# A retuned order of work in a kernel of two attention layers and a mixture of experts

## What was changed

Only tables change. Loads 3 and 4 (first and second expert) go from ticks -2 and 4 to -1 and 6, load 5 from 14 to 25, load 6 from 23 to 31, loads 7 to 10 by one to four ticks. The low parts of weights 2 and 11 go from GpSimd to VectorE, that of 12 from VectorE to GpSimd. Warm-up matmuls go from ticks 14 to 21 to ticks 1 to 13 (19 before, 22 after). The first residual goes from tick 22 to 15 on GpSimd, splits, jobs, values and the second norms move by a few ticks, and fewer jobs are emptied late. What is computed stays the same.

```diff
--- before.py
+++ after.py
@@ -78,26 +78,26 @@
 T_START = (14, 22, 30, 41, 58, 66, 75, 84)
 BOTH_HALVES = (0, 1)
 WARM_UP = 20
-WARM_AFTER = {-19: 6, -5: 1, -2: 1, 6: 4, 7: 1, 14: 1, 17: 1, 19: 2, 20: 1, 21: 1}
+WARM_AFTER = {-19: 6, -5: 1, -2: 1, 1: 1, 2: 1, 3: 1, 4: 1, 6: 3, 7: 1, 8: 1, 9: 1, 10: 1, 12: 1, 13: 1, 19: 1}
 S_AT = {start + i: 8 * m + i for m, start in enumerate(S_START) for i in range(HALF)}
 T_AT = {start + i: 8 * m + i for m, start in enumerate(T_START) for i in range(HALF)}
 
 
 
 JOBS_AT = {
-    -19: [("xt", 0)], -6: [("k1", 0)], -4: [("k1", 1)], -3: [("q1", 0), ("q1", 1), ("foldb", 0), ("xt", 1)],
+    -19: [("xt", 0)], -12: [("k1", 0)], -3: [("k1", 1), ("q1", 0), ("q1", 1), ("foldb", 0), ("xt", 1)],
     -2: [("fold", 0)], -1: [("k1", 2), ("k1", 3)], 1: [("v1", 0)], 2: [("q1", 2)], 3: [("q1", 3)], 5: [("v1", 1)],
-    9: [("mt", 0)], 11: [("k2", 0), ("k2", 1)], 17: [("mt", 1)], 25: [("mt", 2)], 27: [("hd", 0)], 29: [("ot", 0)],
-    32: [("hd", 1)], 34: [("mt", 3), ("k2", 2), ("ot", 1)], 36: [("q2", 0)], 37: [("v2", 0)],
-    39: [("k2", 3), ("q2", 1)], 46: [("hd", 2)], 49: [("ot", 2)], 55: [("mt", 4), ("hd", 3)], 56: [("ot", 3)],
-    58: [("q2", 2)], 60: [("q2", 3)], 61: [("v2", 1)], 62: [("mt", 5)], 70: [("hd", 4)], 71: [("mt", 6)],
-    72: [("ot", 4)], 76: [("hd", 5)], 78: [("ot", 5)], 80: [("mt", 7), ("wo", 0)], 87: [("ht", 0), ("hd", 6)],
+    10: [("mt", 0), ("k2", 0)], 11: [("k2", 1)], 17: [("mt", 1)], 25: [("mt", 2)], 28: [("hd", 0)], 29: [("ot", 0)],
+    32: [("hd", 1)], 33: [("k2", 2)], 34: [("mt", 3), ("ot", 1)], 36: [("q2", 0), ("v2", 0)],
+    40: [("q2", 1), ("k2", 3)], 46: [("hd", 2)], 49: [("ot", 2)], 55: [("mt", 4), ("hd", 3)], 56: [("ot", 3)],
+    58: [("q2", 2)], 59: [("q2", 3)], 61: [("v2", 1)], 62: [("mt", 5)], 70: [("hd", 4)], 72: [("ot", 4), ("mt", 6)],
+    76: [("hd", 5)], 78: [("ot", 5)], 80: [("mt", 7), ("wo", 0)], 87: [("ht", 0), ("hd", 6)],
     90: [("w1", 0), ("ot", 6)], 91: [("gate", 0), ("w1", 1)],
     92: [("w1", 2), ("gt", 0), ("w2", 0), ("w1", 3), ("w2", 1), ("w1", 4), ("hd", 7), ("w2", 2), ("ot", 7),
          ("w2", 3)],
     93: [("w1", 5), ("wt", 0), ("wo", 1)], 95: [("bw", 0)], 96: [("w1", 6)],
-    97: [("w2", 4), ("w1", 7), ("w2", 5), ("ht", 1), ("w2", 6), ("w2", 7), ("gate", 1), ("w1", 8), ("gt", 1), ("w1", 9),
-         ("w1", 10), ("w2", 8), ("w1", 11), ("wt", 1), ("w2", 9)],
+    97: [("w2", 4), ("w1", 7), ("w2", 5), ("ht", 1), ("w2", 6), ("w2", 7), ("gate", 1), ("w1", 8), ("gt", 1),
+         ("w1", 9), ("w1", 10), ("w2", 8), ("w1", 11), ("wt", 1), ("w2", 9)],
     98: [("bw", 1)],
     99: [("w1", 12), ("w2", 10), ("w1", 13), ("w2", 11), ("w1", 14), ("w2", 12), ("w1", 15), ("w2", 13)],
     100: [("w2", 14)], 101: [("w2", 15)],
@@ -105,7 +105,7 @@
 JOBS = [(t, name, number) for t in sorted(JOBS_AT) for name, number in JOBS_AT[t]]
 
 VALUES_AT = {
-    23: [0, 1], 30: [2, 3], 35: [4], 42: [5], 48: [6], 52: [7], 64: [8], 68: [9], 74: [10, 11], 83: [12], 85: [13],
+    23: [0, 1], 30: [2, 3], 35: [4], 41: [5], 48: [6], 52: [7], 63: [8], 68: [9], 74: [10, 11], 82: [12], 85: [13],
     88: [14], 92: [15],
 }
 
@@ -113,26 +113,25 @@
 WEIGHTS = [("att", n) for n in (WQ1, WK1, WV1, WK2, WV2, WO2)] + [(m, e) for e in range(E) for m in ("up", "down")]
 ATT_PAIRS = 3
 EARLY_SPLITS = 2
-POOL_SPLITS = {2, 3, 5, 6, 7, 9, 11, 18, 19}
+POOL_SPLITS = {3, 5, 6, 7, 9, 12, 18, 19}
 LOWS_LATER = 1
 SPLITS_AT = {
-    -19: [2], -1: [3], 8: [4, 5], 9: [6, 7], 15: [8, 9], 20: [10], 21: [11], 27: [12], 29: [13], 32: [14], 36: [15],
-    37: [16], 43: [17], 48: [18], 58: [19], 60: [20], 66: [21],
+    -19: [2], -1: [3], 8: [4, 5, 6, 7], 15: [8, 9], 20: [10], 21: [11], 27: [12], 28: [13], 29: [14], 36: [15],
+    37: [16, 17], 48: [18], 57: [19], 60: [20], 67: [21],
 }
-LOADS_AT = {-2: [3], 4: [4], 14: [5], 23: [6], 31: [7], 32: [8], 39: [9], 43: [10]}
-
-LN1_STATS, LN1_NORM = -6, -2
-CTX_SPLIT = (2, 3)
-CTX_LOAD, GATE_SPLIT, B2_REST = -2, 10, 10
-FOLDED_BIAS = 10
-KEYS_FILL = (32, 48)
-RESIDUAL = (22, 31)
-LN2_VAR, LN2_NORM = (82, 95), (83, 97)
+LOADS_AT = {-1: [3], 6: [4], 25: [5], 31: [6], 32: [7], 33: [8], 40: [9], 47: [10]}
+
+LN1_STATS, LN1_NORM = -7, -2
+CTX_SPLIT = (0, 5)
+CTX_LOAD, GATE_SPLIT, B2_REST = -1, 11, 13
+FOLDED_BIAS = 7
+KEYS_FILL = (33, 49)
+RESIDUAL = (15, 31)
+LN2_VAR, LN2_NORM = (84, 96), (84, 96)
 
 LATE = {
-    ("bw", 0), ("bw", 1), ("foldb", 0), ("hd", 2), ("hd", 6), ("k1", 0), ("k1", 3), ("k2", 0), ("k2", 1), ("mt", 3),
-    ("ot", 2), ("ot", 4), ("ot", 6), ("q1", 1), ("q1", 2), ("q2", 3), ("v1", 0), ("v1", 1), ("v2", 0), ("w2", 9),
-    ("w2", 13), ("wo", 0), ("xt", 1),
+    ("bw", 0), ("bw", 1), ("foldb", 0), ("k2", 0), ("mt", 3), ("ot", 2), ("ot", 4), ("ot", 7), ("q1", 2), ("v1", 0),
+    ("w2", 9), ("w2", 13), ("wo", 0), ("xt", 1),
 }
 FREE_TICK = max(S_AT) + 1
 TICKS = range(min(JOBS_AT), max(JOBS_AT) + 2)
```

## The computation

```python
x = x + xattn(layernorm(x), ctx, ctx)   # below
x = x + ffn(layernorm(x))
# xattn: h = mha(x, x, x, ..1, causal); out = mha(h, ctx, ctx, ..2)
# mha, 16 heads of 16, S = D = 256:
q = xq @ Wq + bq; k = xk @ Wk + bk; v = xv @ Wv + bv       # by head
w = softmax(q k^T * 0.25)                                  # lower triangle if causal
out = (w v) @ Wo + bo
# ffn, 8 experts of 256 x 256, the two best of each token:
scores = x @ W_gate + b_gate
y_e = relu(x @ W1[e] + b1[e]) @ W2[e] + b2[e]
out = sum over the top 2 of scores[e] * y_e
```

## The kernel as it stood

| | |
|---|---|
| time, median of 3 | 161.4 us (160.91 to 161.76) |
| the profiled execution | 161.39 us, spans of the cores 156.7 to 159.7 us |
| busy share: TensorE, VectorE, ScalarE, GpSimd | 92%, 68%, 58%, 44% |
| chain that ended last | TensorE 54%, VectorE 16%, DMA 7%, issue 6%, ScalarE 6%, GpSimd 5% |

### Profiler output for the unedited kernel

The page is one execution under the profiler, slowest core; times in us unless marked ns, Lnnn a source line. Parts: engine busy times, 40 slices in busy tenths (PEclk is TensorE's granted clock), DMA queues, the critical chain, the costliest instruction groups (busy, mean ns, idle before and its releaser), DMA issues.

```text
span 159.7 us, 3414 instructions; the slowest of 8 cores (156.7 to 159.7 us)
## 1 busy us (share of the span) xinstructions
PE 146.9 (92%) x1227; PEld 128.2 (80%) x1227; DVE 108.2 (68%) x327; ACT 92.7 (58%) x186; POOL 70.1 (44%) x88
## 2 busy tenths in 40 slices
PE   6959869888999999979999999999999999999992
PEld 5739668676877887758968775789999999989991
DVE  4466438989979857997898756314855965972444
ACT  7464233456767887736696666786343534736430
POOL 8686954686795942531200001034433430843410
PEclk9999999999999999999999999999999999999998
DMA  3893889965405637651410000000000001000001
GB/s 86 199 297 104 254 258 309 268 213 140 145 15 168 189 116 254 194 165 44 150 54 0 2 4 4 0 0 4 0 0 4 2 0 66 0 4 0 4 0 66
DMA packets 15340, 15.10 MB, mean 95 GB/s; under 512 B 1787, under 2 KB 14427, under 8 KB 15323
## 3 DMA queue, kind: packets, MB, share of 16 engines
q1 hardware_dynamic: 14811, 14.03, 30.3%
q10 hardware_dynamic: 512, 0.85, 1.6%
HBM read 7.98 MB, written 0.52 MB: 53 GB/s over the span
## 4 chain that ended last, share of the span: by engine, by line
PE 54%; DVE 16%; DMA 7%; issue 6%; ACT 6%; POOL 5%; SPq 2%; ACTq 1%; POOLq 1%; DVEq 0%
PE g_bank L899 15%; PE s_bank L1068 8%; PE o_bank L1102 8%; PE t_bank L1081 7%; PE s_bank L899 6%; DMA prob<-in_watt 4%; PE g_bank L909 3%; DMA stack_k<-w_down 3%; DVE mx L716 3%; POOL prob L525 2%; SPq L366 2%; DVE s_bank L723 2%; POOL staging_q L530 2%; DVE sums L813 1%; DVE s_bank L720 1%
## 5 line engine op out<-in xcount | busy, mean ns | idle before, releaser
L556 ACT ACTIVATE prob<-t_bank 128x384 f32<-128x384 f32 (+1 forms) x64 | 32.4, 543 | 12.5 <-PE t_bank L1081 9.4
L1068 PE MATMUL s_bank<-stack_k,stack_q 128*128 128x256 f32 x128 | 28.7, 311 | 3.3 <-DVE mx L723 1.6
L1068 PEld LDWEIGHTS s_bank<-stack_k,stack_q 128*128 128x128 f32 x128 | 19.6, 189 | 9.5 <-DVE mx L723 3.3
L1081 PE MATMUL t_bank<-stack_q,stack_k 128*128 128x256 f32 x128 | 26.1, 292 | 0.0
L716 DVE TENSOR_REDUCE mx<-s_bank 128x2 f32<-128x512 f32 x32 | 20.9, 686 | 2.2 <-PE s_bank L1068 2.0
L530 POOL TENSOR_TENSOR staging_q<-raw_own,staging_q 128x512 fp32r<-128x512 f32 x10 | 12.9, 1292 | 18.7 <-ACT staging_q L632 18.6
L1081 PEld LDWEIGHTS t_bank<-stack_q,stack_k 128*128 128x128 f32 x128 | 19.2, 189 | 2.0 <-ACT prob L556 1.4
L525 POOL TENSOR_SCALAR_AFFINE_SELECT prob<-prob 128x256 f32<-128x256 f32 x32 | 14.0, 453 | 10.9 <-ACT prob L556 10.8
L899 PE MATMUL g_bank<-act_t,w_up 128*128 128x256 f32 x132 | 17.6, 284 | 0.0
L899 PEld LDWEIGHTS g_bank<-act_t,w_up 128*128 128x128 f32 x132 | 16.5, 191 | 0.4 <-issue 0.4
L723 DVE CUSTOM_DVE_ANT_0 s_bank<-s_bank,cst 128x256 f32<-128x256 f32 x32 | 14.9, 465 | 0.0
(11 more groups left out here) (156 smaller groups left out, 284.4 us busy)
## 6 DMA issues: line engine op xcount, KB each, us to landing
stack_k<-w_down SPq DMA_DIRECT2D x24, 128.0 KB, 2.7
sums<-in_w SPq DMA_DIRECT2D x4, 512.0 KB, 3.5
raw_own<-in_w SPq DMA_DIRECT2D x4, 512.0 KB, 3.9
prob<-in_watt SPq DMA_DIRECT2D x3, 512.0 KB, 7.0
stack_q<-staging_q SPq DMA_DIRECT2D x12, 128.0 KB, 2.1
stack_q<-staging_q ACTq DMA_DIRECT2D x3, 256.0 KB, 4.5
stack_q<-staging_q SPq DMA_DIRECT2D x3, 256.0 KB, 4.6
x_in<-in_x SPq DMA_DIRECT2D x2, 256.0 KB, 4.5
```

The costliest lines, as they stand in the source:

```text
L556: nc.scalar.activation(prob[:, h % HALF, low:], t_bank[n % 2][:, low:], ACT.Exp, scale=HD ** -0.5) \
L1068: return nc.tensor.matmul(s_bank[g % 2][:, c * S:(c + 1) * S], stack_q[q][:, at(h), c * P:(c + 1) * P], stack_k[q][:, at(h), h % 2, :], st ...
L1081: return nc.tensor.matmul(t_bank[n % 2][:, col:col + S], stack_k[u % B][:, at(h), h % 2, c * P:(c + 1) * P], stack_q[u % B][:, at(h), :], ...
```

## A guess before measuring

TensorE has no gap in the experts' part, which the diff leaves alone, so only work ahead, above all the first layer's attention, could move the end: -0.6 - 0.6 + 0.4 = -0.8 us, giving 160.6 us, range 159.3 to 162.2.

## Timing with the edit

The kernel now needs 3.3% more time.

The changed kernel takes 166.99 us (166.26 to 167.26) against 161.46 us for the kernel before, a ratio of 1.0327 with a 95% interval of 1.0283 to 1.0372. It is 3.3% slower; the medians lie 5.5 us apart.

The account below looks back on a forecast made before the run.

Parts of the forecast that it names:

- The load ticks move nothing.: SyncE's transfers: program order stays the same and loads go out when their buffer's former splits are done; worth 0.0 us.
- 0.6 us gained between 39 and 46 us: First layer's attention: four warm-up matmuls go (0.9 us), VectorE takes weights 11's low part in idle time; 0.6 us kept.
- 0.6 us gained between 23 and 39 us: Ticks 1 to 13, VectorE the limit: added warm-up matmuls beside waiting TensorE, key products split, casts earlier; 0.6 of 1.07 us idle.
- 0.4 us lost behind weights 12 on GpSimd: Just before the masks at 50.04 us: low part takes 1.29 us on GpSimd, 0.69 on VectorE; +0.4 us on the chain.
- The strongest way to the other side,: First masks: GpSimd's residual and weights delay masks and values products about a microsecond twice, warm-ups hold scores; 162.4 us; slower 0.17.

## Looking back

### Why the prediction was wrong

The forecast was 160.6 us, from two gains of 0.6 us and one loss of 0.4 us; the time was 166.99 us.

The main cause is a wait between VectorE and GpSimd that the sum had no term for. In the changed kernel GpSimd does the first residual at tick 15, and on the stalled cores its residual, masks and a weight's low part follow one another without a gap. VectorE's subtraction for the second expert's up weights asks in the middle of that, and on five of eight cores it lasts 4.1 us instead of 0.69 us: it is done 0.55 us after GpSimd's last instruction of the run. The row maxima wait behind it, TensorE waits 3.41 us for them, and in or behind that wait its granted clock falls to half (0.50). With the residual alone put back to tick 22 that instruction took 0.69 us on all cores, and the ratio fell from 1.0327 to 1.0075. With that subtraction moved to GpSimd and the residual left at tick 15, the ratio was 1.0112. The residual's place alone does not make the stall: moved to tick 15 in the kernel before, it left the time as it was (1.0001).

Step by step:

- *The load ticks move nothing.* Right in its ground: SyncE's list of transfers is the same, item by item, in both kernels. No run put these ticks back alone, so the 0.0 us itself is not measured.
- *0.6 us gained between 39 and 46 us, from four warm-up matmuls less and VectorE's idle time.* The failing step is that VectorE's low parts cost 0.69 us wherever they stand, and that the residual's move had no term in the sum. I added up the busy time of each engine as though an instruction's duration belonged to it alone. With the residual put back to tick 22, which takes the stall away, the stretch from the first shifted scores to the first products with the values is 7.28 us instead of 8.07 us. But the stretch ahead of it is 0.9 us longer, so that from the first scores to those products nothing was gained: 21.6 us instead of 21.0 us in the median.
- *0.6 us gained between 23 and 39 us.* Wrong in sign: first scores to first shifted scores took 13.85 us instead of 12.95 us. TensorE did not have the time there that I gave to the added warm-up matmuls; with the old warm-up ticks put back it was 13.59 us, so they make about a quarter of a microsecond of it. The rest was not isolated.
- *0.4 us lost behind weights 12 on GpSimd.* The stretch from the first products with the values to the second layer's first query product did lose about 0.6 us (13.73 us instead of 13.16 us with the residual put back). But with weights 12 back on VectorE as well it stayed at 13.80 us, and there the core that was read waits 0.43 us for the first heads' rows, whose transpose had moved by a tick. With that transpose back instead it stayed at 13.74 us. So weights 12 alone is not the loss; what is stays open.
- *The strongest way to the other side,* GpSimd's residual delaying the masks, 162.4 us, named the right edit and the wrong path. GpSimd was not late for the masks: with 1.3 us more work ahead of them (that subtraction moved to GpSimd) the products with the values came 7.68 us after the first shifted scores, without the stall. What it did was shut out VectorE.

The trace of the kernel before held the sign. On core 2 the low part of weights 4 took 1.10 us. On core 6, whose rows the forecast used, it took 0.69 us: there VectorE asked 0.13 us before GpSimd's subtraction ended. Core 2:

```profile
30.59 1.27 POOL L518 TENSOR_TENSOR w_att<-raw_own,w_att 128x512 fp32r<-128x512 f32 x1
...
31.31 1.10 DVE L686 TENSOR_TENSOR w_att<-raw_own,w_att 128x512 fp32r<-128x512 f32 x1
...
31.80 0.23 POOL L467 MEMSET wg_flat<- 128x152 f32 x1
```

VectorE asked at 31.31 us, GpSimd's subtraction ended at 30.59 + 1.27 = 31.86 us, and VectorE at 32.41 us, 0.55 us later, beside a GpSimd instruction that only writes (a memset). One such row with two durations for one shape would have hinted that these engines wait for each other.

The Trainium skill, "SBUF — State Buffer", sections "Who interferes with whom" and "Summary: rules for kernel authors", says that a VectorE instruction with two SBUF inputs contends with a GpSimd instruction that reads SBUF, and that the one that comes second is blocked until the other ends. The rows agree for a single pair: 1.10 us on core 2 before, 1.24 us on core 2 of the changed kernel. They agree too that one SBUF input does not contend: the row maxima, whose other input is in PSUM, take 0.47 us with GpSimd's residual at work. For a run of instructions the measurement differs: on five cores VectorE was blocked until all seven of them had ended and not only the first.

### What to carry to other kernels

An instruction's duration in a profile is not its own where two engines block each other: look for the same shape with two durations, and see what the other engine did meanwhile, before work moves between VectorE and GpSimd. A gap in GpSimd's queue can be what lets VectorE through, and closing it by moving an "idle" piece of work can cost several times that piece. On eight cores whose slowest counts, one core with such a wait is enough: of the changed kernel's six executions on record none has a slowest core under 164.5 us.

### What was not expected of the hardware

- A blocked VectorE instruction shows as busy. The stall appears in no list as idle time of VectorE: the stretch from 39 to 46 us reads 7.00 us busy of 7.00.
- Whether VectorE came in between two GpSimd instructions went with when it asked. The residual is two instructions of 0.73 us. On all nine stalled cores, five of the changed kernel and four of the one with the old warm-up matmuls, VectorE asked inside the first, 0.51 to 0.66 us after its start, and got in only when GpSimd had no work left. Of the seven other cores of these two profiles six asked inside the second, 0.75 to 1.00 us after the start, and were let in behind it. The seventh asked at 0.62 us and came in between the two. With the residual at tick 15 in the kernel before, all eight asked inside the second and waited for its rest and one mask. No run moved the moment alone, so whether it decides, and why, is open.
- With the wait of 3.4 us TensorE's granted clock fell to 0.50 (1.2 of 2.4 GHz) on all five stalled cores: on cores 5 and 7 while it still waited, on cores 0, 1 and 6 only when it had been at work again for 1.0 to 1.2 us. A pair of shifted scores then took 0.63 us instead of 0.40 us. From shifted scores to values, the stalled cores lost 3.2 to 4.7 us against the 7.26 to 7.90 us of the others, of which the blocked instruction itself is 3.4 us. Cores 5 and 7, where the clock stayed low twice as long as on the other three, took 11.93 us and those 11.13 to 11.15 us.
